# Attention on one core: the diagonal mask of the scores added by VectorE while it takes the maximum, instead of by a TensorE product

### What does this kernel compute?

```python
def _L0_attn_ref(x, Wq, Wk, Wv, Wo):
    HEADS = 16
    B, T, _ = x.shape
    Dh = Wq.shape[1] // HEADS
    q = (x @ Wq).reshape(B, T, HEADS, Dh)
    k = (x @ Wk).reshape(B, T, HEADS, Dh)
    v = (x @ Wv).reshape(B, T, HEADS, Dh)
    scores = jnp.einsum('bthd,bshd->bhts', q, k)
    mask = jnp.tril(jnp.ones((T, T), dtype=scores.dtype))
    scores = scores * mask
    attn = jax.nn.softmax(scores / T ** 0.5, axis=-1)
    out = jnp.einsum('bhts,bshd->bthd', attn, v).reshape(B, T, HEADS * Dh)
    return out @ Wo
```

### Which lines change?

The mask product is left out, and TensorE reports the unit after the score product. VectorE takes the maxima of the 32 diagonal units of a step with an instruction that adds the mask to the scores (in place, in PSUM) and reduces the sum by maximum. The waiting for the scores goes to a semaphore increment of its own ahead of it. The mask becomes a float32 tile of 512 columns, zero but for the last 128. The other 16 units keep the plain maximum.

```diff
         def _(dve):
             def maximum(it, n):
                 i, h, lo, hi = A_UNITS[n]
+                here, best = a_ps[:, n % 2, 0:hi - lo], max_of[:, lo // HALF, h, i:i + 1]
                 dve.wait_ge(s_A, it * NA + n + 1)
-                dve.tensor_reduce(max_of[:, lo // HALF, h, i:i + 1], a_ps[:, n % 2, 0:hi - lo], AX.X, ALU.max).then_inc(s_Ac, 1)
+                if hi == P * (i + 1):
+                    dve.sem_inc(s_right, 1)
+                    dve.tensor_tensor_reduce(here, here, const["hide_right"][:, HALF - (hi - lo):HALF], 1.0, -3e38,
+                                             ALU.add, ALU.max, best).then_inc(s_Ac, 1)
+                else:
+                    dve.tensor_reduce(best, here, AX.X, ALU.max).then_inc(s_Ac, 1)
...
-                diagonal = hi == P * (i + 1)
                 pe.wait_ge(s_Ac, it * NA + n + 1)
-                last = pe.matmul(a_ps[:, n % 2, 0:hi - lo], qs[par][0:QK_ROWS, h, i * P:(i + 1) * P],
-                                 ks[par][0:QK_ROWS, h, lo:hi], start=True, stop=True)
-                if diagonal:
-                    last = pe.matmul(a_ps[:, n % 2, hi - P - lo:hi - lo], const["ident_bf"][:, :], const["hide_right"][:, :],
-                                     start=False, stop=True, skip_group_check=True)
-                last.then_inc(s_A, 1)
+                pe.matmul(a_ps[:, n % 2, 0:hi - lo], qs[par][0:QK_ROWS, h, i * P:(i + 1) * P],
+                          ks[par][0:QK_ROWS, h, lo:hi], start=True, stop=True).then_inc(s_A, 1)
...
-    g["hide_right"] = np.where(key > query, np.float32(HIDDEN), np.float32(0)).astype(bf)
+    g["hide_right"] = np.where(np.arange(-3 * P, P)[None] > query, np.float32(HIDDEN), np.float32(0))
```

More of the change, by code:

```diff
@@ L1416, in attention @@
         s_Ac = sem("a_scores_used")
+        s_right = sem("a_diagonal_begun")
         chain = sem("dve_steps")
```

### What did one profiled run look like?

The page is one execution under the profiler, slowest core; times in us unless marked ns, Lnnn a source line. Parts: engine busy times, 40 slices in busy tenths (PEclk is TensorE's granted clock), DMA queues, the critical chain, the costliest instruction groups (busy, mean ns, idle before and its releaser), DMA issues. The chain is left out here.

```text
span 3112.1 us, 45512 instructions
## 1 busy us (share of the span) xinstructions
PE 2627.9 (84%) x12888; PEld 1682.6 (54%) x12888; DVE 2094.2 (67%) x4272; ACT 1494.1 (48%) x2758; POOL 770.8 (25%) x734
## 2 busy tenths in 40 slices
PE   6999986898988997799996999967677777689987
PEld 5888853344444443688884666642232222366665
DVE  5666577667666673466554776758888888667765
ACT  3323222366666665232324565555555555365654
POOL 1000010122322333110001211116565666412110
PEclk9999988799999999799997999978888889799998
DMA  4211136122222220221110111100000000011102
GB/s 149 69 58 49 64 120 197 35 64 70 66 63 68 64 64 26 85 69 59 52 59 28 55 48 33 55 10 1 1 0 0 0 0 1 3 52 55 54 27 82
DMA packets 128293, 159.97 MB, mean 51 GB/s; under 512 B 20672, under 2 KB 83072, under 8 KB 127824
## 3 DMA queue, kind: packets, MB, share of 16 engines
q1 hardware_dynamic: 128176, 158.60, 17.1%
HBM read 131.91 MB, written 26.25 MB: 51 GB/s over the span
## 5 line engine op out<-in xcount | busy, mean ns | idle before, releaser
L1669 DVE TENSOR_REDUCE a_max_of<-a_a 128x1 f32<-128x512 f32 (+3 forms) x768 | 397.4, 553 | 178.1 <-PE a_a L1746 113.8
L1596 ACT ACTIVATE a_probs<-a_b 128x512 f32<-128x512 f32 (+3 forms) x768 | 340.3, 505 | 201.5 <-PE a_b L1758 191.6
L2107 POOL TENSOR_TENSOR a_hc<-a_h,a_c_bc 128x512 f32<-128x512 f32 x256 | 324.4, 1272 | 99.9 <-DVE a_h L2024 80.1
L2261 PE MATMUL a_y<-a_hc,w_ident 128*128 128x512 f32 x512 | 307.5, 714 | 39.1 <-POOL a_hc L2107 38.5
L921 ACT ACTIVATE a_u<-a_u,w_f_b 128x512 f32<-128x512 f32 x336 | 221.4, 659 | 241.3 <-PE a_u L1021 237.5
L1743 PE MATMUL a_a<-a_k_stack,a_q_stack 96*128 96x512 bf16 (+3 forms) x768 | 258.2, 346 | 75.9 <-DVE a_max_of L1669 36.6
L755 DVE SCALAR_TENSOR_TENSOR a_hid<-a_u,a_gelu_b,a_gate_bc 128x512 f32<-128x512 f32 x320 | 238.0, 748 | 120.5 <-ACT a_u L921 58.8
L374 ACT ACTIVATE a_silu<-a_x 128x512 f32<-128x512 f32 x160 | 95.5, 597 | 458.6 <-PE a_x L464 458.6
L233 DVE TENSOR_TENSOR a_prod<-a_silu,a_x 128x512 f32<-128x512 f32 x160 | 109.9, 687 | 233.4 <-PE a_x L470 231.9
L1758 PE MATMUL a_b<-a_q_stack,a_k_stack 99*128 99x512 bf16 (+3 forms) x768 | 246.2, 336 | 13.9 <-ACT a_probs L1596 10.8
L1550 POOL TENSOR_SCALAR_AFFINE_SELECT a_probs<-a_probs 128x512 f32<-128x512 f32 x128 | 81.2, 634 | 481.9 <-ACT a_probs L1596 481.9
(11 more groups left out here) (247 smaller groups left out, 6266.1 us busy)
## 6 DMA issues: line engine op xcount, KB each, us to landing
a_gate_bc<-gate_rows SPq DMA_DIRECT2D x288, 256.0 KB, 3.9
qk_parts<-a1i_parts SPq DMA_DIRECT2D x96, 128.0 KB
v_rows<-a1i_v_pad SPq DMA_DIRECT2D x8, 1024.0 KB, 5.3
a_v_group<-v_rows SPq DMA_DIRECT2D x16, 512.0 KB, 4.5
a_inv_wide<-den_rows SPq DMA_DIRECT2D x64, 128.0 KB, 2.7
a_q_stack<-qk_parts SPq DMA_DIRECT2D x32, 192.0 KB, 3.0
a_k_stack<-qk_parts SPq DMA_DIRECT2D x96, 64.0 KB, 3.0
a_k_stack<-qk_parts SPq DMA_DIRECT2D x32, 192.0 KB, 3.2
```

The source lines that it names most:

```text
L1596: act.activation(probs[:, j % 2, h, lo:hi], b_ps[:, n % 3, lo % HALF:(hi - 1) % HALF + 1], ACT.Exp, scale=float(T) ** -0.5).then_inc(s_exp, 1)
L1669: dve.tensor_reduce(max_of[:, lo // HALF, h, i:i + 1], a_ps[:, n % 2, 0:hi - lo], AX.X, ALU.max).then_inc(s_Ac, 1)
L2107: pool.tensor_tensor(hc[:, s % 4, :], h[:, s % 4, :], c_bc[:, (s // 2) % 2, :], ALU.mult).then_inc(s_hc, 1)
L2261: pe.matmul(y_ps[:, m, :], const["ident"][:, :], hc[:, s % 4, :], start=(s < 2), stop=(s >= SLOTS - 2)).then_inc(s_y, 1)
```

### How fast was the old version?

| what | value |
|---|---|
| median of 3 runs | 3112.25 us (3108.84 to 3115.38) |
| profiled execution, its own time | 3113.82 us |
| its span in the profile | 3112.1 us |
| mean granted TensorE clock | 0.922 |
| TensorE busy | 2627.9 us (84%) |
| VectorE busy | 2094.2 us (67%) |
| ScalarE busy | 1494.1 us (48%) |
| GpSimd busy | 770.8 us (25%) |

### What happened to the run time?

The edit cost 0.55% of the run time.

The changed kernel takes 3131.8 us (median of 10 runs, 3123.26 to 3136.75) against 3115.3 us for the kernel before (10 runs beside it): a ratio of 1.0055, 95% interval 1.0044 to 1.0066, so 0.55% slower. The profiled execution has a span of 3133.9 us at a mean granted clock of 0.911 (0.922 before).

The account below looks back on a forecast made before the run. TensorE looked like the limit, but often waits on VectorE's maxima through two PSUM buffers. Per step, +1.8 us at 20 units less 0.7 us at 12: about +1 us, 16 us in all, 3126 us; 8 in 10 between 3092 and 3168.

Parts of the forecast that it names:

- The direction and the sum: Attention stage, 16 steps: net about +1 us a step, 16 us in all, slightly slower at 3126 us; chance of slower 0.55.
- The delay of one unit: VectorE's 32 new maxima a step: 0.1 to 0.2 us more for each, say 0.15, 4.8 us a step.
- The nearest row: Profile row on VectorE: an add of PSUM and SBUF over 512 elements, 691 ns against 687 for the plain maximum.
- How much of it counts: 20 of a step's 32 units put where VectorE paces the buffers, +0.09 us each on balance: +1.8 us a step.
- What the products give back: 512 mask products off TensorE, about 0.06 us each: at most 1.9 us a step, 31 us if TensorE bound everywhere.
- The way to the other side: Cheap new instruction, absorbed by VectorE's idle third; half or more of TensorE's 31 us back: about 3094 us; faster 0.28.
- a stretch at full granted clock: One attention step of about 41 us: TensorE busy 36.74 us, VectorE 28.20, ScalarE 25.54.

### Why was the prediction right, and where its terms were not?

**The main cause.** Every diagonal maximum is taken later, and at part of the units TensorE waits for it, because the product after next goes into the same one of two PSUM buffers. With the new maxima undone and the mask products left out, the kernel took 3104.4 us; with the new maxima it takes 3131.8 us. That is 27 us lost on VectorE's side, against some 9 us gained by leaving out the 512 products. A semaphore increment put in front of the maximum to do its waiting is about half of the loss: alone it took the kernel before from 3113.2 to 3131.5 us, and the kernel without mask products from 3104.4 to 3119.3 us. The longer instruction is the rest. A third PSUM buffer, which would test the part of the buffers by itself, was not run.

**The direction and the sum: right.** A time of 3126 us was forecast, about 1 us more in each of 16 steps; 3131.8 us came, 16.5 us above the 3115.3 us measured beside it. (The forecast's own 16 us on the 3112.25 us it had before it make 3128 us, not 3126.) The reason given, that the buffers are paced by VectorE and that a later maximum costs more there than a product saves, is what the runs showed.

**The delay of one unit: too small.** The prediction put 0.1 to 0.2 us, 0.15, on each new maximum. Where VectorE waits for its scores, a plain maximum starts 0.54 us after its score product, one with the increment in front 0.65 us: 0.11 us for the increment. The instruction adds 0.12 us, 0.23 us in all. The nearest row had been well chosen for the body (691 ns against 701 ns), but the 141 ns read of the accumulator behind it and the cost of the separate wait had no row.

**How much of it counts: too much.** 20 of 32 units were put on the path, which makes 20 x 0.15 x 16 = 48 us. The measured 27 us are 27 / (512 x 0.23) = 23% of the whole delay. The trace of the kernel before shows where it counts: at 9 of the 32 diagonal units of a step (medians over 12 steps) the next product into the buffer starts 0.06 to 0.12 us after the maximum's end, so TensorE is waiting for it; at the other 23 it starts 0.25 to 2.1 us after, more than the delay. From these numbers an upper estimate is 9 x 0.23 x 16 = 33 us. So the number of units on the path was the worst of the sum's terms, 20 in place of 9.

**What the products give back: too much.** Each was credited with its full 0.06 us, 31 us in all, on either side of the path. Leaving them out gave 9 to 12 us in three pairs of kernels. An estimate by the same 9 units, 9 x 0.06 x 16 = 8.6 us, comes near it; that the products give nothing at the other units is not shown by a run. Both terms were some 20 us too large and cancelled: the sum was right by more luck than its terms deserved.

**The way to the other side.** 3094 us was named, for a new instruction that costs little. The kernel with the plain maximum and no mask products shows that even a maximum at no extra cost ends at 3104.4 us.

**The clock was left out.** The prediction read a stretch at full granted clock and took it for all. Of 13 like steps of attention in each profiled execution, 3 ran below full clock before, and 7 after the change; at full clock the mean step grew only from 41.46 to 41.66 us, so 13 x 0.20 = 2.6 of the 16.0 us in these steps are seen at full clock and the other 13.4 us in steps of lowered clock. The clock is still not the cause to look for first: with the mask products back beside the new maxima it was as before (3 of 13 steps), and the kernel took 3139.9 us, longer still. And against the kernel with plain maxima and no mask products, the step at full clock grew from 40.62 to 41.66 us. But a part of the change's loss goes with the clock. The median of the mean clock over all runs moved from 0.921 to 0.915 (0.918 with plain maxima and no mask products), and among the runs of one kernel 0.001 less of mean clock goes with about 1.3 us more (a fit over 84 runs). By this estimate some 8 us of the 16.5 go with the lowered clock. Why the change lost the clock in more steps than the kernels with only one half of it is open: each kernel's steps are known from one profiled execution.

### What carries over to other kernels?

When work is moved to another engine, price the hand-over as well as the instruction: here a wait put into an instruction of its own held each waiting unit back by 0.11 us, as much as the new instruction did. Then count the units at which the next engine really waits (9 of 32 here) before multiplying. Before crediting removed products with their issue time, ask which wait ends last beside them; here a third of that time came back. An accumulating instruction is to be counted with the read of its accumulator.

### What did the runs show of the hardware?

- The semaphore increment shows as an instruction of 21 ns in VectorE's queue, but the maximum behind it started 0.11 us later than one that carries its wait itself (0.65 against 0.54 us after the score product's start). Its listed duration does not show that delay. The queue's row in the kernel after:

```profile
L1672 DVEq EVENT_SEMAPHORE  x512: 21/21/357, 538.3 to 1210.9; - x171
```

- The accumulator's read of 141 ns starts before the body's listed end (body from 544.47 for 0.57 us, read at 544.96), so it adds about 0.08 us over the plain maximum, not 0.14 us. And the next body can begin before the read's own listed end: it began at 544.99 us, the read ended at 545.10.
- At the beginning of a step of the kernel after, TensorE had been idle for 0.7 and 0.4 us of two successive 2 us windows; its clock was 0.50 in the next four, and back at 1.00 some 10 us later. Idle time alone does not tell: later in the same step TensorE was idle for 0.9 us of a 2 us window, and the clock stayed at 1.00.

```profile
1125.00:1127.00 2.00, 1.09 (x15) 0.54 (x18) 1.91 (x6) 0.62 (x2) 0.64 (x1) 1.00 0.01 2
```
